# GpSimd's second addition of x behind the last units' factors, VectorE's last statistics ahead of its last maximum, and another order of stores

## The edit

On GpSimd `output_step(2)` and `output_step(3)` stand ahead of both additions, and `output_added(1)` stands behind `unit_rstd(2, 4)` and `output_step(4)`. On VectorE `crossed_stats(4)` and `quant_scale(4)` stand ahead of `output_rows(1)`, with the statistics first. The store of unit 1 is issued after those of units 2 and 3. No instruction is added or removed.

```diff
             store(0)
-            store(1)
             store(2)
             store(3)
+            store(1)
             store(4)
             stores_landed()
...
             unit_rstd(2, 2)
             unit_rstd(2, 3)
-            output_added(0)
-            output_added(1)
             output_step(2)
             output_step(3)
+            output_added(0)
             unit_rstd(2, 4)
             output_step(4)
+            output_added(1)
...
             quant_scale(3)
+            crossed_stats(4)
+            quant_scale(4)
             output_rows(1)
-            quant_scale(4)
-            crossed_stats(4)
             output_last(2)
             output_last(3)
             output_last(4)
```

## What the kernel has to compute

```python
x = x + causal_attention(layernorm(x))                  # one head, width 256
n = layernorm(x)                                        # cross part, on the raw context
h = einsum('eth,efh->etf', n, ctx)
x = x + einsum('etf,efh->eth', gelu(h) * h, ctx)
n = layernorm(x) @ H                                    # H: Hadamard matrix / 16
step = clip(max(abs(n), axis=-1), 1e-5) / 7             # 4-bit quantisation per row
q = clip(round(n / step), -8, 7) * step
x = x + q @ ternary(weight).T                           # ternary weight with a scale per output
```

## The kernel as it stood

| what | before |
|---|---|
| time, median of 3 runs | 63.5 us (63.44, 63.50, 64.92) |
| the profiled execution | 63.88 us |
| its span on the slowest core (core 5) | 62.2 us |
| spans of the 8 cores | 60.8 to 62.2 us |
| PE busy | 56.1 us, 90% |
| DVE busy | 48.5 us, 78% |
| ACT busy | 42.8 us, 69% |
| POOL busy | 34.8 us, 56% |

### Profiler output for the unedited kernel

One profiled execution on the slowest core, in us unless ns is written; L12 is line 12 of the kernel. 1 busy time (PEld: TensorE's weight loads), 2 busy tenths in 40 slices (PEclk: granted clock), 3 DMA queues, 4 the chain that ended last, 5 costly groups with the idle time before them and its releaser, 6 DMA issues.

```text
span 62.2 us, 1334 instructions; the slowest of 8 cores (60.8 to 62.2 us)
## 1 busy us (share of the span) xinstructions
PE 56.1 (90%) x437; PEld 42.6 (69%) x437; DVE 48.5 (78%) x136; ACT 42.8 (69%) x100; POOL 34.8 (56%) x67
## 2 busy tenths in 40 slices
PE   2999979999999999999999999999999999978700
PEld 0335747688886599899748988597587988755400
DVE  1054048979999779999999999999969898996830
ACT  2610084987796876899987999866965978986300
POOL 4006007000808910199988995188298969899800
PEclk9999999999999999999999999999999999999996
DMA  0793754959400000000000000000000000002672
GB/s 0 197 162 76 214 194 136 244 150 271 170 0 0 11 0 0 0 0 11 11 0 0 5 0 0 0 0 0 0 0 0 11 0 0 0 0 79 248 258 90
DMA packets 2614, 3.94 MB, mean 63 GB/s; under 512 B 432, under 2 KB 1072, under 8 KB 2608
## 3 DMA queue, kind: packets, MB, share of 16 engines
q1 hardware_dynamic: 2464, 3.87, 24.1%
q10 hardware_dynamic: 144, 0.00, 0.1%
HBM read 2.82 MB, written 1.05 MB: 62 GB/s over the span
## 4 chain that ended last, share of the span: by engine, by line
PE 38%; DVE 19%; ACT 12%; POOL 11%; DMA 10%; issue 3%; SPq 1%; POOLq 0%; DVEq 0%
PE bank L1001 25%; DMA wq_sb<-in_wq 10%; ACT xn L570 3%; POOL yout L401 3%; PE bank L1151 3%; POOL rstd L391 3%; POOL sums L415 3%; DVE pT_lo L836 3%; DVE oscale L844 2%; PE bank L1059 2%; ACT prob L556 2%; ACT pT_hi L563 2%; ACT L580 2%; PE bank L1178 2%; PE bank L1165 2%
## 5 line engine op out<-in xcount | busy, mean ns | idle before, releaser
L691 DVE BATCH_NORM_STATS2 st<-x 128x6 f32<-128x512 f32 x10 | 6.9, 695 | 5.1 <-DMA x<-in_x 5.0
L363 POOL TENSOR_TENSOR rstd<-var,mhalf 128x2 f32<-128x2 f32 x4 | 2.8, 699 | 14.1 <-DVE var L703 14.1
L1010 PE MATMUL bank<-warm 128*128 128x512 bf16 x14 | 5.8, 577 | 1.2 <-DVE warm L695 1.2
L391 POOL TENSOR_TENSOR rstd<-var,mhalf 128x2 f32<-128x2 f32 (+1 forms) x10 | 6.5, 645 | 0.8
L415 POOL TENSOR_TENSOR sums<-x 128x256 f32<-128x256 f32 (+1 forms) x10 | 5.9, 619 | 0.4 <-DVE x L864 0.3
L1001 PE MATMUL bank<-v_hi,pT_hi 128*128 128x256 f16 x20 | 5.5, 273 | 0.0
L1001 PE MATMUL bank<-v_lo,pT_hi 128*128 128x256 f16 x20 | 5.5, 272 | 0.0
L1001 PE MATMUL bank<-v_hi,pT_lo 128*128 128x256 f16 x20 | 5.5, 272 | 0.0
L408 POOL TENSOR_TENSOR xv<-x,late_sb 128x512 f32<-128x512 f32 x4 | 5.1, 1276 | 0.0
L570 ACT ACTIVATE xn<-x,shift,rstd 128x256 f32<-128x256 f32 x8 | 4.5, 596 | 0.8 <-DVE shift L722 0.8
L556 ACT ACTIVATE prob<-bank,ebias,exp_scale 128x128 f32<-128x128 f32 (+3 forms) x8 | 4.9, 616 | 0.0
(11 more groups left out here) (148 smaller groups left out, 170.9 us busy)
## 6 DMA issues: line engine op xcount, KB each, us to landing
x<-in_x SPq DMA_DIRECT2D x4, 256.0 KB, 3.9
out_y<-yout SPq DMA_DIRECT2D x3, 256.0 KB, 2.4
wk_sb<-in_wk SPq DMA_DIRECT2D x1, 256.0 KB, 3.2
wq_sb<-in_wq SPq DMA_DIRECT2D x2, 128.0 KB, 6.3
wvT_sb<-in_wvT SPq DMA_DIRECT2D x1, 256.0 KB, 5.9
wfT_sb<-in_wffnT SPq DMA_DIRECT2D x1, 256.0 KB, 4.6
ctx_sb<-in_ctx_kv SPq DMA_DIRECT2D x2, 128.0 KB, 4.8
late_sb<-in_late SPq DMA_DIRECT2D x1, 256.0 KB, 4.9
```

Of the source, the lines that this page charges most:

```text
L363: nc.gpsimd.tensor_tensor(rstd0[b][:, tiles], var0[b][:, tiles], mhalf[:, tiles], ALU.pow)\
L391: nc.gpsimd.tensor_tensor(rstd[k][u][:], var[k][u][:], mhalf[:, 0:n], ALU.pow).then_inc(rstd_ready[k], 1)
L691: return nc.vector.bn_stats(dst.rearrange("p i s -> p (i s)"), src[:, first:first + 2, :].rearrange("p i c -> p c i"))
L1010: mm(WF_BANK[:], warm[:, 0:P], warm[:], start=True, stop=True)
```

## A guess before measuring

The end was taken to be bound by a relay: GpSimd's last factor, VectorE's scaling, the sync queue's store, the drain. VectorE's gain of some 0.35 us meets a fuller last burst, +0.3 us in all: predicted 63.8 us, between 63.2 and 64.3.

## On the chip

The kernel now needs 0.8% more time.

The kernel after takes 63.84 us (median of 12 runs, beside 63.33 us for the kernel before in the same rounds). The ratio of the two is 1.008, 95% interval 1.005 to 1.011: slower by 0.3 to 0.7 us, and within 2%. The ratio leaves out disturbed executions, and the profiled execution of after was one (65.35 us; its core 6 lost about 2 us ahead of the last stretch), so the two traces are compared by the last stretch of all eight cores and shown on core 5, whose span is 61.9 us.

What follows compares the result with a forecast made beforehand.

Steps and rivals of the forecast that it cites:

- The work: GpSimd's last factor ends at 57.8, its second addition about 59.1; VectorE's last rows end about 59.3, some 0.35 us earlier.
- Unit 4's maximum does not move: On VectorE, unit 4's statistics (0.6 us) go first, yet its maximum starts near 55.7 as before, after Hadamard products.
- The issue of the stores: Sync queue at the end: stores of units 2, 3, 1 and 4 issued at about 58.3, 58.8, 59.15 and 59.55.
- The drain: Last burst of stores: 768 KB from about 59.1 at some 340 GB/s take 2.3 us, to 61.4 instead of 61.05: +0.3 us.
- The sum: Whole kernel: +0.3 us from the last burst of stores, predicted 63.8 us; chance 0.93 of staying within 2%.
- The other side: Last burst does not fill the queue; the last store, issued 0.15 to 0.35 us earlier, lands that much earlier: 63.2 us.

## Looking back

### Why the prediction was right

The main cause of the slowdown: the change makes unit 1's 256 KB ready 0.3 us after TensorE's last product instead of about 1.2 us before it, so that 768 KB instead of 512 KB go out behind one another in the last burst, on DMA engines that are full. Just ahead of that burst the engines now move nothing (from 57.60 to 58.20 on core 5, with the last product's end at 58.08), where unit 1's data had gone out before. From TensorE's last product to the end of the span the kernel took 3.81 us instead of 3.45; with unit 1's store left out it took 3.01, while leaving the same store out of the kernel before changed nothing (3.49).

- **The work.** It was forecast that the factor of the last unit would come about 1 us before the last product's end, that VectorE would then be held by TensorE alone, and that its last rows would end 0.35 us earlier. They did: GpSimd's last factor was ready at 57.16 with the product's end at 58.08 on core 5, and VectorE was done 0.52 us after the product instead of 0.88, on every core. The price, the second addition of x, was forecast to end 0.35 us after the product; it ended 0.30 after.
- **Unit 4's maximum does not move.** It was forecast that the statistics put ahead of it would not delay it, as TensorE's Hadamard product ends only then. The maximum starts 3.09 us before the last product's end in both traces (55.66 against 58.75, 54.99 against 58.08), and VectorE even waits 0.21 us for TensorE there.
- **The issue of the stores.** Forecast were starts of 0.45 before, 0.05, 0.40 and 0.80 us after the last product for units 2, 3, 1 and 4; on core 5 unit 2 came 0.54 before, unit 3 0.01 before, unit 1 0.37 after and unit 4 0.87 after. The last issue took 0.44 us instead of 0.33. So of VectorE's 0.36 us the last store started 0.05 earlier and was issued 0.07 later. This did not matter: with unit 1's store issued by ScalarE the last store went out 0.43 us sooner, and the stretch was 3.84 us, the same as 3.81.
- **The drain.** Forecast were 768 KB in 2.3 us at some 340 GB/s, ending 0.3 us later than before. Data ended 2.73 us after the last product instead of 2.39, with the engines full at 340 to 381 GB/s. By its own figures the forecast drain ends 0.35 us later (61.4 for 61.05); it was entered as 0.3. In the Trainium skill, the page "DMA: Bandwidth & Descriptors", section "Specifications", puts the HBM limit of one core at about 358 GB/s; the half microseconds with full engines measured here lie around it, between 305 and 389, and the four of the kernel after have a mean of 362. The same page, section "Issuing engines are not separate DMA queues", says that transfers started by different engines run on the same 16 DMA engines and interleave; the run with unit 1's store moved to ScalarE agrees in that its end did not move (3.84 us beside 3.81).
- **The sum.** Forecast +0.3 us; the stretch shows +0.36 (0.41 unrounded), and the time +0.5, between +0.3 and +0.7 (ratio 1.008, 1.005 to 1.011). That 63.84 us fell so near the forecast 63.8 is partly luck: the forecast started from 63.5 us for the kernel before, which took 63.33 over 12 runs, and its step was smaller than the measured one by about as much. The rest, if there is any beyond the stretch, lies in no step that the traces show; TensorE's and ScalarE's instructions are the same in the same order.
- **The other side.** The strongest way to a faster kernel was said to be a last store issued 0.15 to 0.35 us earlier into engines with room. By the forecast's own issue times it would start only 0.12 earlier. Neither the gain nor the room came: it started 0.05 us earlier on core 5 (0.87 instead of 0.92 after the product), ended later, and the engines had no room.

Of the parts of the change, these are now told apart. The factors of units 2 and 3 made ahead of both additions, alone, gave 1.002 (0.998 to 1.006) and a stretch of 3.32 us: no loss. The new order of the stores alone, with unit 1 ready early, made the stretch 4.32 us: a loss of 0.87, since it holds ready bytes back. The whole change with the old order of stores took 64.45 us beside 63.28, ratio 1.016, stretch 4.60 us: once unit 1 is late, the new order repairs part of the harm. What remains is what makes unit 1 late: the second addition behind unit 4's factor, and VectorE's rows of unit 1 behind its last maximum, which feed it. These two moves were not tried one without the other. The trace of after shows that both matter: VectorE's rows ended 1.47 us before the last product (3.04 before it in the kernel before), and GpSimd, busy with unit 4's statistics and factor, began the addition only 0.97 before it.

### What to carry to other kernels

Near the end of a kernel, an engine's order is also the order in which output becomes ready: sum the bytes that will stand behind one another from the first store of the last burst, divide by the rate that the trace shows (here about 340 to 380 GB/s), and compare with what the last store alone would need. Where the DMA engines had room, its last byte moved 1.0 to 1.1 us after its issue ended (with unit 1's store left out of the kernel after, and with only the factors of units 2 and 3 moved); in the kernel after it took 1.4. Where the burst ends later than the last store alone would, as here, bytes made ready early were worth more than a shorter wait of the last engine, and a second issuing queue brought nothing. Look also for idle DMA engines just ahead of the burst: what could have gone out there is what a late unit costs. When runs scatter, a stretch from an event that the change cannot move to the end of the span, over all cores, resolved about 0.1 us here.

### What the runs showed of the hardware that was not expected

- The sync engine's issue of a store takes longer when it follows another at once: 0.33 to 0.35 us for a store issued apart, 0.42 to 0.46 us for one issued right behind another (0.45 and 0.44 for the last two of the kernel after), with 0.4 to 0.5 us from start to start. The store issued by ScalarE between two of the sync engine's took 0.35, and the sync engine's next one 0.33.
- From the last moved byte to the end of the span passed 1.0 to 1.2 us in the medians of all eight kernels (1.06 before, 1.08 after, 1.09 with unit 1's store left out of the kernel after, 1.23 at most), however long the burst ahead of it. So most of a gain in the burst reaches the end.
